# Attention with TensorE's order written for four key blocks at a time

**Profiler page.** How to read it: one execution, slowest core, us unless ns; L and a number is a source line. 1 busy time by engine, 2 the same in 40 slices (tenths; PEclk the granted TensorE clock), 3 DMA queues, 4 the chain that set the end, 5 groups by cost and what they waited for, 6 DMA issues and landing times.

```text
span 3537.1 us, 50813 instructions
## 1 busy us (share of the span) xinstructions
PE 3387.7 (96%) x19008; PEld 1491.6 (42%) x19008; DVE 3005.0 (85%) x3296; ACT 2415.6 (68%) x4657; POOL 596.9 (17%) x570
## 2 busy tenths in 40 slices
PE   7888677999999999999999999999999999999899
PEld 5555432333333333333333333333333333333377
DVE  7888677888888888888888888888888888888387
ACT  3333214777777777777777777777777777777733
POOL 3454430111111111111111111111111111111110
PEclk9999887999999999999999999999999999999999
DMA  5222212111111111111111111111111111110011
GB/s 181 88 87 88 104 62 90 40 41 42 42 43 42 43 40 43 41 41 42 41 42 40 40 40 41 40 40 40 40 40 40 40 40 41 42 42 18 1 45 51
DMA packets 196001, 177.42 MB, mean 50 GB/s; under 512 B 136512, under 2 KB 166464, under 8 KB 183232
## 3 DMA queue, kind: packets, MB, share of 16 engines
q1 hardware_dynamic: 194672, 173.56, 15.6%
q10 hardware_dynamic: 1104, 0.85, 0.1%
HBM read 121.84 MB, written 50.33 MB: 49 GB/s over the span
## 4 chain that ended last, share of the span: by engine, by line
PE 90%; DVE 6%; issue 1%; DMA 1%; POOL 1%; ACT 1%; SPq 0%; DVEq 0%; POOLq 0%; ACTq 0%
PE ps L1038 32%; PE ps L1053 29%; PE ps L902 15%; PE ps L873 5%; PE ps L963 3%; PE ps L1066 2%; PE ps L930 2%; DVE xres L717 2%; PE ps L866 1%; DMA vsl<-v_scr 1%; DVE mx L727 1%; PE ps L1060 1%; DVE gate L714 1%; DVE rot L758 0%; DVE bn L666 0%
## 5 line engine op out<-in xcount | busy, mean ns | idle before, releaser
L727 DVE TENSOR_REDUCE mx<-ps 128x1 f32<-128x1024 f32 x2048 | 2408.9, 1217 | 361.4 <-PE ps L902 359.0
L635 ACT ACTIVATE probs<-ps 128x512 f32<-128x512 f32 x4096 | 2114.6, 603 | 497.1 <-PE ps L1038 491.6
L1038 PE MATMUL ps<-q_slot,k_slot 50*128 50x512 f32 x4096 | 1506.8, 449 | 9.5 <-ACT probs L635 9.1
L902 PE MATMUL ps<-k_slot,q_slot 48*128 48x512 f32 x4096 | 1242.9, 449 | 56.6 <-DMA vsl<-v_scr 29.6
L1038 PEld LDWEIGHTS ps<-q_slot,k_slot 50*128 50x128 f32 x4096 | 680.3, 185 | 1227.0 <-ACT probs L635 1110.8
L1053 PE MATMUL ps<-probs,vsl 128*32 128x512 f32 x8192 | 1091.9, 605 | 0.7 <-ACT probs L635 0.7
L902 PEld LDWEIGHTS ps<-k_slot,q_slot 48*128 48x128 f32 x4096 | 516.5, 186 | 135.9 <-DVE mx L727 61.1
L477 POOL TENSOR_TENSOR rowsum<-oT,minus_one 128x16 f32<-128x16 f32 x64 | 186.5, 2914 | 1340.9 <-DVE oT L822 1340.9
L1053 PEld LDWEIGHTS ps<-probs,vsl 128*32 128x32 f32 x8192 | 161.2, 108 | 251.0 <-ACT probs L635 170.6
L494 POOL TENSOR_TENSOR xres<-y_sb,xres 128x256 f32<-128x256 f32 x64 | 47.2, 737 | 767.4 <-ACT y_sb L615 767.4
L963 PE MATMUL ps<-x2T,w_qkv 128*128 128x512 f32 x256 | 141.6, 703 | 0.7 <-ACT x2T L568 0.7
(11 more groups left out here) (57 smaller groups left out, 1515.1 us busy)
## 6 DMA issues: line engine op xcount, KB each, us to landing
q_slot<-qk_scr SPq DMA_DIRECT2D x128, 256.0 KB
k_slot<-qk_scr SPq DMA_DIRECT2D x128, 256.0 KB
qk_scr<-high SPq DMA_DIRECT2D x32, 512.0 KB, 4.2
qk_scr<-rot SPq DMA_DIRECT2D x32, 512.0 KB, 4.9
q_slot<-qk_scr SPq DMA_DIRECT2D x128, 128.0 KB
k_slot<-qk_scr SPq DMA_DIRECT2D x128, 128.0 KB
v_scr<-vout SPq DMA_DIRECT2D x16, 512.0 KB, 2.9
vsl<-v_scr SPq DMA_DIRECT2D x64, 128.0 KB
```

The costliest lines, as they stand in the source:

```text
L635: nc.scalar.activation(probs[:, s % 2, j, :], bank(("score", n, s, j)), ACT.Exp, scale=SCALE).then_inc(exps, 1)
L727: nc.vector.tensor_reduce(mx[:, b % 2, pair // 2, pair % 2:pair % 2 + 1], m_ps[:, k:k + 2, :].rearrange("p a n -> p (a n)"), AX.X, ALU.max ...
L902: return nc.tensor.matmul(m_ps[:, kc % 2 if early else kc, :], q_slot[b][rows, qb * P:(qb + 1) * P].bitcast(F32R), k_slot[b][rows, kc * 51 ...
L1038: nc.tensor.matmul(bank(("score", n, s, j)), k_slot[b][rows, s * P:(s + 1) * P].bitcast(F32R), q_slot[b][rows, j * 512:(j + 1) * 512].bitc ...
```

**Timings so far.**

| | before |
|---|---|
| median of 3 runs, us | 3543.42 (3541.26 to 3564.88) |
| the profiled execution, us | 3538.91 |
| its span, us | 3537.1 |
| PE busy | 3387.7 us (96%), 19008 instructions |
| DVE busy | 3005.0 us (85%) |
| ACT busy | 2415.6 us (68%) |
| POOL busy | 596.9 us (17%) |
| chain that ended last | PE 90%, DVE 6% |
| the chain's largest lines | L1038 32%, L1053 29%, L902 15% |

**Task.**

```python
x = x + 0.5 * ffn(layernorm(x))
x = x + attn(layernorm(x))
x = x + 0.5 * ffn(layernorm(x))

def attn(x):
    q, k, v = heads(x @ qkv_w.T + qkv_b)        # b, 16 heads, 2048, 16
    q, k = rotate(q), rotate(k)                 # rotary position
    a = softmax(q @ k.T * hd ** -0.5, axis=-1)
    return (a @ v) @ proj_w.T + proj_b
```

**Change tried.** TensorE's order is written out for groups of four key blocks. Scores are numbered 0 to 15 from the group's first, `score(n, s0, 16)` is the first of the next group. The value steps of the first two blocks of a group stand back to back; the one of the block before the group opens it, and the third block's stands alone. Maximum products, until now in pairs, stand singly between scores. The once-per-head work has its place by block and score. ScalarE takes its instructions in the order of the ring as before; the ring, the probabilities' two buffers and VectorE's order stay.

```diff
-ATTN_STEP, PROJECT_STEP = 4, 6
+GROUP = 4
+ATTN_AT, PROJECT_AT, SHIFT_AT = (4, 2), (6, 3), (10, 3)
+AHEAD = 2
 RING = 3
-OPEN_STEP = 11
+OPEN_AT = (12, 2)
...
+            def max_product(n, s0, k):
+                units = [t for s in range(s0, s0 + GROUP) for t in max_units(n, s)]
+                if k < len(units):
+                    of, u = n + units[k][0], units[k][1]
+                    if k % 2 == 0:
+                        max_pair_free(landed(of, of // BATCH), of % BATCH, u)
+                    last = max_unit(landed(of, of // BATCH), of % BATCH, u)
+                    if k % 2:
+                        last.then_inc(mps, 1)
...
+            def group(n, s0):
...
+                if s0:
+                    add_values(n, s0 - 1)
+                elif n:
+                    add_values(n - 1, KB - 1)
+                misc(n, s0, 2)
+                score(n, s0, 2)
+                score(n, s0, 3)
+                max_product(n, s0, 0)
+                max_product(n, s0, 1)
+                score(n, s0, 4)
+                max_product(n, s0, 2)
+                max_product(n, s0, 3)
+                score(n, s0, 5)
+                score(n, s0, 6)
+                max_product(n, s0, 4)
+                max_product(n, s0, 5)
+                score(n, s0, 7)
+                score(n, s0, 8)
+                max_product(n, s0, 6)
+                score(n, s0, 9)
+                max_product(n, s0, 7)
+                score(n, s0, 10)
+                add_values(n, s0)
+                add_values(n, s0 + 1)
+                misc(n, s0 + 2, 3)
+                max_product(n, s0, 8)
+                score(n, s0, 11)
+                score(n, s0, 12)
+                max_product(n, s0, 9)
+                max_product(n, s0, 10)
+                max_product(n, s0, 11)
+                score(n, s0, 13)
+                add_values(n, s0 + 2)
+                score(n, s0, 14)
+                max_product(n, s0, 12)
+                score(n, s0, 15)
+                max_product(n, s0, 13)
+                max_product(n, s0, 14)
+                max_product(n, s0, 15)
+                score(n, s0, 16)
+                score(n, s0, 17)
 
             def head(n, b, h):
-                for s in range(KB):
...
-                    if s:
-                        add_values(n, s - 1)
-                    elif n:
-                        add_values(n - 1, KB - 1)
...
-                    units = max_units(n, s)
-                    score_unit(n, s, QC - 1)
-                    if units:
-                        (ahead, u), of = units[0], n + units[0][0]
-                        max_pair_free(landed(of, of // BATCH), of % BATCH, u)
-                        max_unit(landed(of, of // BATCH), of % BATCH, u)
-                        max_unit(landed(of, of // BATCH), of % BATCH, u + 1).then_inc(mps, 1)
-                    next_score(n, s, 0)
-                    next_score(n, s, 1)
...
-                    next_score(n, s, 2)
+                for s0 in range(0, KB, GROUP):
+                    group(n, s0)
 
-            for j in range(QC - 1):
+            for j in range(AHEAD):
                 score_unit(0, 0, j)
```

More of the change, by code:

```diff
@@ L66, in max_done, with misc_turn @@
     return max(s for s in range(KB) if (1, UNITS - 1) in max_units(n, s))
-ATTN_STEP, PROJECT_STEP = 4, 6
+GROUP = 4
+ATTN_AT, PROJECT_AT, SHIFT_AT = (4, 2), (6, 3), (10, 3)
+AHEAD = 2
 RING = 3
-OPEN_STEP = 11
+OPEN_AT = (12, 2)
 EARLY_STEP = CHUNKS - 2
 EARLY_PAIRS = 8 + 10 + 8
[L80 to L87, removed]
+def misc_turn(n, s, j):
+    if (s, j) == ATTN_AT and n > 0:
         return "attn"
-    if s == PROJECT_STEP and n > 0:
+    if (s, j) == PROJECT_AT and n > 0:
         return "project"
-    if n + 1 < HEADCOUNT and s == shift_step(n):
+    if (s, j) == SHIFT_AT and n + 1 < HEADCOUNT:
         return "shift"
@@ L100, in ring_turns @@
         for s in range(KB):
[L101 to L104, removed]
+            for j in range(QC):
+                if misc_turn(n, s, j):
+                    turns.append((misc_turn(n, s, j), n, s, j))
+                turns.append(("score", n, s, j))
     return turns
@@ L620, in head @@
                 for s in range(KB):
-                    if known(n, HEADCOUNT - 1) and s == OPEN_STEP:
-                        evacuate_T(f2, 0, 0)
                     for j in range(QC):
[L624 to L631, removed]
+                        if n == HEADCOUNT - 1 and (s, j) == OPEN_AT:
+                            evacuate_T(f2, 0, 0)
+                        misc = misc_turn(n, s, j)
+                        if misc == "attn":
+                            copy_attn(n - 1, bank((misc, n, s, j))[:, 0:DIM])
+                        elif misc == "project":
+                            copy_projection(n - 1, bank((misc, n, s, j))[:, 0:DIM])
+                        elif misc == "shift":
+                            copy_shift(n + 1, bank((misc, n, s, j)))
                         act.wait_ge(sps, UNITS * n + QC * s + j + 1)
@@ L1039, in score_unit, with score @@
                                  q_slot[b][rows, j * 512:(j + 1) * 512].bitcast(F32R), start=True, stop=True).then_inc(sps, 1)
-            def next_score(n, s, j):
-                n, s = (n, s + 1) if s + 1 < KB else (n + 1, 0)
+            def score(n, s0, k):
+                n, f = (n, QC * s0 + k) if QC * s0 + k < UNITS else (n + 1, QC * s0 + k - UNITS)
                 if n < HEADCOUNT:
-                    score_unit(n, s, j)
+                    score_unit(n, f // QC, f % QC)
             def add_values(n, s):
@@ L1078, in _ @@
                 max_pair(landed(1, 0), 1, u)
-            def head(n, b, h):
-                for s in range(KB):
[L1082 to L1086, removed]
-                    if s:
-                        add_values(n, s - 1)
-                    elif n:
-                        add_values(n - 1, KB - 1)
[L1091 to L1100, removed]
-                    units = max_units(n, s)
-                    score_unit(n, s, QC - 1)
-                    if units:
-                        (ahead, u), of = units[0], n + units[0][0]
-                        max_pair_free(landed(of, of // BATCH), of % BATCH, u)
-                        max_unit(landed(of, of // BATCH), of % BATCH, u)
-                        max_unit(landed(of, of // BATCH), of % BATCH, u + 1).then_inc(mps, 1)
-                    next_score(n, s, 0)
-                    next_score(n, s, 1)
[L1110 to L1114, removed]
-                    next_score(n, s, 2)
@@ new lines, in misc @@
+            def misc(n, s, j):
+                kind = misc_turn(n, s, j)
+                if kind:
+                    bank_free((kind, n, s, j))
+                    to = bank((kind, n, s, j))
+                if kind == "attn":
+                    transpose_attn(n - 1, to[:, 0:DIM].rearrange("p (k t) -> p k t", k=KO))
+                elif kind == "project":
+                    project(n - 1, to[:, 0:DIM])
+                elif kind == "shift":
+                    transpose_shift(n + 1, to)
@@ new lines, in group @@
+            def group(n, s0):
+                if n == 0 and s0 == KB - GROUP:
+                    pe.wait_ge(ones_ld, ONES_LD * BATCH)
+                if n == HEADCOUNT - 1 and s0 == KB - GROUP:
+                    pe.wait_ge(mxd, PAIRS * HEADCOUNT)
+                    transpose_chunk(t_ps, xn, f2.xn, f2.tps, 0)
+                if s0:
[39 more added lines that the diff above has]
+                score(n, s0, 17)
```

**After the run.** Slower: a run takes 9.7% more time than it did.

The changed kernel takes 3893.36 us (median; 3891.2 to 3901.06) against 3546.89 us for the kernel before in the same series: a ratio of 1.0971, interval 1.0928 to 1.1014. It is 9.7% slower, about 346 us; 155 us more was forecast.

What follows compares the result with a forecast made beforehand. TensorE's order was taken to bound the kernel: a group of four blocks goes from 10.4 to 11.0 us, and 256 groups x 0.6 us add 155 us, giving 3,700 us, between 3,600 and 3,800.

Steps and rivals of the forecast that it cites:

- The direction: Whole kernel: slower by over 1%, chance 0.86; within 1%, 0.05; faster by over 1%, 0.09.
- the one start of TensorE saved: Joining two value steps in every four removes one 0.43 us wait between a score and the value products.
- the gap made: At the joined value steps: two back to back take about 1.9 us, a longer gap between scores.
- The group followed: Four key blocks traced from the score after the first value step: 11.0 us, against 10.4 us before.
- ScalarE's wait for a probabilities buffer: Exponentials of block s0+2 need the values of s0, now after score 10: ScalarE idle from 3.6 to 5.1 us.
- The duration of the pair: Two value steps back to back on TensorE: about 1.9 us, running from 4.0 to 5.95 us in the group.
- The other side: Waits overlap better, TensorE alone bounds: each group saves 0.5 us, 130 us in all, about 3,410 us; faster by over 1%: 0.09.

**Why the prediction was wrong: the waits were right, the clock was missed.**

The main cause of the measured outcome is the join of two value steps. With the two steps taken apart again, and all else as changed, the kernel takes 3649.71 us in place of 3893.36; with only the join put into the kernel before, it takes 3860.66 us in place of 3552.88. The join costs in two ways, waits and a TensorE clock that falls to half (182 of the 346 us lost), and the prediction had the first of them. A group is four blocks of 128 keys, and a value step the products of one block with the values.

- **The direction, and that the one start of TensorE saved is worth less than the gap made.** Right. The second of two joined steps starts 0.88 us behind the first, so the pair holds TensorE 1.9 us and saves about 0.5 us. But no score starts in 2.3 us, and ScalarE stands idle 1.67 us at the pair.
- **The group followed.** Right for groups at full clock. With the score behind the opening value step at 0, the prediction had the last score ahead of the pair at 3.6, the pair from 4.0, the third value step at 7.25 and the last at 10.0 us; in a head's fourth group at full clock they stand at 3.63, 4.06, 7.37 and 10.04. A group was to take 11.0 us, and the fourth of a head takes 11.05. All 254 groups at full clock would have cost 163 us more, against 155 forecast. That the sums lie so close is in part luck: 0.6 us was forecast for every group, and at full clock the four of a head grew by 0.73, 0.35, 0.86 and 0.62 us, so the once-per-head work did not cost what it had cost.
- **ScalarE's wait for a probabilities buffer, from 3.6 to 5.1 us.** It is there (1.67 us, from 3.58 to 5.25) and for the most part hidden: a third buffer took it away and gained 62 us of 346, as the next wait, for the score behind the pair, took its place (1.41 us).
- **The duration of the pair, "about 1.9 us".** This is the step that failed. It holds in half of the groups. In the others the granted clock is at its lower level, 1.2 GHz, and the pair takes 3.1 to 3.6 us. In the kernel before, value steps stood 2.6 us apart and the clock stayed at 2.4 GHz through attention. Now about 4 us pass from the end of the opening step to the pair, in which TensorE has 17 products on half of its rows each and waits for ScalarE and VectorE in between; near the end of that stretch, or just as the pair starts, the clock falls. 129 groups lose 1.4 us each: 182 us, the part that the forecast lacked. Adding work shows it: with each of the eight maximum products in that stretch made twice, and the pair left joined, 5 falls are left of 129, and the kernel with more work is 98 us faster.
- **The other side, "TensorE alone bounds".** It would have given groups of some 9.9 us; the shortest in the trace takes 11.03 us, and the kernel before needs 10.43 us on average even in the shortest places of a head.
- **What lies beside the join.** With the join taken out, the order of the other products costs some 97 us (3649.71 against 3552.88 us); beside the join it adds only 33 us (3893.36 against 3860.66 us). The trace shows scores held behind a maximum product that waits for VectorE (TensorE stands idle 0.26 to 0.3 us there, and never so between 1,000 and 3,300 us of the trace before), and with the join taken out the reductions have 17% of the chain that ended last, against 1% before. Maximum products stand singly and scores run one less ahead in it; which of the two costs how much was not tried alone.

On the clock, the Trainium skill, "TensorE: Matmul & The Clock Gate", section "What's actually happening", says that the default is throttled and that activity lifts it, and that there are two levels, 1.2 and 2.4 GHz. The trace agrees on the two levels: its clock records hold 1.00 and 0.50 alone. That section's table puts the fall after an idle stretch. With the join taken out, the only fall in attention came so, in a wait of 6.11 us for a DMA; but in the changed kernel one came behind a stretch in which TensorE's records cover 3.81 of 3.85 us. By the trace, being busy in the profile's sense was no protection.

On the gap around a value step, the Trainium skill, "TensorEngine Tiling (Array Packing)", section "Key Properties", says that a change of tiling mode drains TensorE. The traces fit it, though no run here shows a drain apart from the times: a value step, on four column tiles, starts 0.43 us behind a score on half of the rows, while a second value step starts 0.88 us behind the first where a score starts 1.00 us behind it. That is all that joining had to gain.

**What to carry to other kernels.**

Joining the long steps of an engine saves its changes of mode but leaves its consumers one long gap; set the gap against what the buffers hold (here three scores against 2.3 us) before counting the saving. And joining long steps in one place parts them in another: in the thinner stretch between, TensorE's clock may fall, and the next long step pays for it. In a stretch of many short products like this one, read the granted clock ahead of all else, and price a new order at both clocks if it makes a stretch thinner than any that the trace before holds.

**What the runs showed of the hardware that was not expected.**

- TensorE's clock fell to 1.2 GHz behind 3.85 us of which its matmul records covered 3.81. With eight products more in the same stretch of a group the records covered less, 3.56 of 3.85 us, and the clock stayed. What differed was how many there were: 21 against 27. The kernel before, whose clock stayed too, has 3,037 in 500 us of attention, or 23 in 3.85 us. Whether it is their number that counts was not tried.
- Making products twice made the changed kernel faster: 2,000 more matmul records, 98 us less.
- The falls in the changed kernel hit about half of the groups, in every place of a head (32, 32, 35 and 30 of some 64). With the join alone in the old order they hit mostly one place, the first (59 of 63), and few of the others. Why one group is hit and the next of its kind is not stays open.
